# Queries and keys projected ahead of V, the first mixed queries placed between GpSimd's rotation chunks, and the loop over batches written out

## What was changed

On TensorE the order per chunk (queries, V, keys in turns) becomes queries and keys for all four chunks, then V for all four. VectorE and ScalarE follow: all chunks of keys first, then all of V. GpSimd rotates chunk 0, mixes tiles 0 and 1, rotates chunk 1, mixes tile 2, rotates chunk 2, mixes tile 3, rotates chunk 3, and mixes tiles 4 to 6. The four chunks of the transposed input have a buffer each (two of them in `pr`), so all are loaded ahead. The tables of the keys move to the upper half of `AX`. TensorE's wait for the low parts of V moves from the end of the projections to the first turn of tile 0. The hardware loop over batches becomes a loop written out on all engines, so that the batch number is a constant.

```diff
         wv_s = plf[:, KT * 4 * P:KT * (4 * P + DIM)].rearrange("p (k f) -> p k f", k=KT)
-        axf = AX[:, :, :, :, :].rearrange("p t q s n -> p (t q s n)").bitcast(F32)
+        axf = AX[:, TG // 2:TG, :, :, :].rearrange("p t q s n -> p (t q s n)").bitcast(F32)
         cosk, sink = (axf[:, i * NP * CW:(i + 1) * NP * CW].rearrange("p (c n) -> p c n", c=NP) for i in range(2))
-        xT_s = [phf[:, i * KT * CW:(i + 1) * KT * CW].rearrange("p (k n) -> p k n", k=KT) for i in range(2)]
+        prf = pr[:, :, :].rearrange("p a n -> p (a n)")
+        xT_s = [f[:, i * KT * CW:(i + 1) * KT * CW].rearrange("p (k n) -> p k n", k=KT) for f in (phf, prf) for i in range(2)]
         raw = [part(2 * CW).rearrange("p (o n) -> p o n", o=2) for _ in range(2)]
...
         s_w = sem("s_w")
-        s_xT = [sem("s_xT0"), sem("s_xT1")]
+        s_xT = [sem(f"s_xT{c}") for c in range(NC)]
         s_k = sem("s_k")
...
-                sp.dma_start(xT_s[c % 2], xT[b][:, :, c * CW:(c + 1) * CW]).then_inc(s_xT[c % 2], 16)
+                sp.dma_start(xT_s[c], xT[b][:, :, c * CW:(c + 1) * CW]).then_inc(s_xT[c], 16)
             tables()
-            for c in range(2):
+            for c in range(NC):
                 keys_load(0, c)
...
             for b in range(B):
-                sp.wait_ge(s_k, b * (2 * NC) + 4)
-                keys_load(b, 2)
-                sp.wait_ge(s_v, b * (2 * NC) + 4)
-                keys_load(b, 3)
...
                 if b + 1 < B:
-                    for c in range(2):
+                    for c in range(NC):
+                        if c == 2:
+                            sp.wait_ge(s_mp, b * MP + MP_SLOTS)
                         keys_load(b + 1, c)
...
             barrier(g, 1)
-            with g.Fori(0, B) as b:
-                for c in range(NC):
+            for b in range(B):
+                def queries(c):
                     n = slice(c * CW, (c + 1) * CW)
...
                     g.tensor_tensor(Q[:, 1, n], tc, td, ALU.add).then_inc(s_rq, 1)
-                g.wait_ge(s_rq, b * (6 * NC) + 6 * NC)
-                g.wait_ge(s_kp, (b + 1) * (4 * NC))
-                apart(g)
...
-                for t in range(LEAD):
+                def first_tile(t):
                     mixq(0, t, True)
...
                     mixq_low(0, t)
+                queries(0)
+                g.wait_ge(s_rq, b * (6 * NC) + 6)
+                apart(g)
+                for t in range(2):
+                    first_tile(t)
+                queries(1)
+                first_tile(2)
+                queries(2)
+                first_tile(3)
+                queries(3)
+                g.wait_ge(s_rq, b * (6 * NC) + 6 * NC)
+                g.wait_ge(s_kp, (b + 1) * (4 * NC))
+                apart(g)
+                for t in range(TG // 2, LEAD):
+                    first_tile(t)
                 for it in range(NIT):
...
             barrier(a, 1)
-            with a.Fori(0, B) as b:
+            for b in range(B):
                 for c in range(NC):
...
                                      bias=bqk_s[:, f:f + 1]).then_inc(s_raw, 1)
+                    for k, kr in enumerate((kr0, kr1)):
+                        a.wait_ge(s_rk, b * (4 * NC) + 4 * c + 1 + k)
+                        a.activation(KH[:, c % 2 * KT + k, c // 2, :], kr, ACT.Copy,
+                                     scale=KSCALE).then_inc(s_kh, 1)
+                for c in range(NC):
                     if c == 0:
...
                         a.activation(V[:, JC * c + 2 * h:JC * c + 2 * h + 2, :, 0, :], vb[h], ACT.Copy).then_inc(s_vh, 1)
-                    for k, kr in enumerate((kr0, kr1)):
-                        a.wait_ge(s_rk, b * (4 * NC) + 4 * c + 1 + k)
-                        a.activation(KH[:, c % 2 * KT + k, c // 2, :], kr, ACT.Copy,
-                                     scale=KSCALE).then_inc(s_kh, 1)
...
+                    if first and t == 2:
+                        a.wait_ge(s_rq, (b + 1) * (6 * NC))
+                        a.wait_ge(s_rk, (b + 1) * (4 * NC))
+                        a.wait_ge(s_vl, (b + 1) * (2 * NC))
                     mixed(0)
...
-            with v.Fori(0, B) as b:
+            for b in range(B):
                 v.memset(colmax[:, :], LOW).then_inc(s_dv, 1)
...
-                    def v_bias():
-                        for h in range(2):
-                            n_v = b * (2 * NC) + 2 * c + h
-                            v.wait_ge(s_v, n_v + 1)
-                            if c >= 1:
-                                v.wait_ge(s_vl, n_v - 1)
-                            v.tensor_tensor(vb[h].rearrange("p j g d -> p j (g d)"),
-                                            psP[:, h, :].rearrange("p (j d) -> p j d", j=2),
-                                            bv_s[:, :].unsqueeze(1).broadcast_to([P, 2, DIM]),
-                                            ALU.add).then_inc(s_vc, 1)
-                    for work in ((v_bias, rope), (rope, v_bias))[part]:
-                        work()
+                    rope()
                     for k, kr in enumerate((kr0, kr1)):
...
                                                op0=ALU.mult, op1=ALU.subtract).then_inc(s_rk, 1)
+                for c in range(NC):
+                    for h in range(2):
+                        n_v = b * (2 * NC) + 2 * c + h
+                        v.wait_ge(s_v, n_v + 1)
+                        if c >= 1:
+                            v.wait_ge(s_vl, n_v - 1)
+                        v.tensor_tensor(vb[h].rearrange("p j g d -> p j (g d)"),
+                                        psP[:, h, :].rearrange("p (j d) -> p j d", j=2),
+                                        bv_s[:, :].unsqueeze(1).broadcast_to([P, 2, DIM]),
+                                        ALU.add).then_inc(s_vc, 1)
                     for h in range(2):
...
             barrier(pe, 1)
-            with pe.Fori(0, B) as b:
+            for b in range(B):
                 pe.wait_ge(s_w, b * NW_DMA + NW_DMA)
...
                     for half in range(2):
-                        pe.wait_ge(s_xT[half], b * (8 * NC) + 16 * (c // 2) + 16)
+                        pe.wait_ge(s_xT[c // 2 * 2 + half], b * 16 + 16)
                     for f in range(2):
...
                                 mm = pe.matmul(psS[half * HP:(half + 1) * HP, 2 + f, :], wqk_s[:, k, w0:w0 + HP],
-                                               xT_s[half][:, k, :], start=k == 0, stop=k == KT - 1,
+                                               xT_s[c // 2 * 2 + half][:, k, :], start=k == 0, stop=k == KT - 1,
                                                tile_position=(0, half * HP))
...
-                    xc = xT_s[c % 2]
-                    pe.wait_ge(s_xT[c % 2], b * (8 * NC) + 16 * (c // 2) + 16)
+                    xc = xT_s[c]
+                    pe.wait_ge(s_xT[c], b * 16 + 16)
                     for f in range(2):
...
-                    xc = xT_s[c % 2]
+                    xc = xT_s[c]
                     for h in range(2):
...
                 for c in range(NC):
-                    for work in ((queries, values, keys), (keys, queries, values))[c % 2]:
-                        work(c)
+                    queries(c)
+                    keys(c)
+                for c in range(NC):
+                    values(c)
                 pe.wait_ge(s_raw, (b + 1) * (2 * NC))
-                pe.wait_ge(s_vl, (b + 1) * (2 * NC))
                 pe.wait_ge(s_rk, (b + 1) * (4 * NC))
...
                         pe.wait_ge(s_plg, T + 1 + 1)
-                    if not fresh:
+                    if fresh:
+                        pe.wait_ge(s_vl, (b + 1) * (2 * NC))
+                    else:
                         pe.wait_ge(s_ml, T * NC + 2 * hf + 1)
```

## The computation

```python
def attn(x):                                    # (4, 2048, 256)
    q, k, v = split(x @ Wqkv.T + bqkv)          # 16 heads of 16
    q, k = apply_rope(q), apply_rope(k)
    logits = einsum('bhid,bhjd->bhij', q, k) * 16 ** -0.5
    logits = einsum('bhij,gh->bgij', logits, Wpre)
    a = softmax(logits, axis=-1)
    a = einsum('bhij,gh->bgij', a, Wpost)
    return einsum('bhij,bhjd->bhid', a, v) @ Wout.T + bout
x = layernorm(x + attn(x))
x = layernorm(x + soft_moe(x))                  # dispatch, 16 experts, combine
```

## The kernel as it stood

| what | value |
|---|---|
| time, median of 3 | 8314.1 us (8303.17 to 8323.11) |
| profiled execution: its own time | 8313.78 us |
| profiled execution: span | 8311.6 us |
| TensorE matmul busy | 7998.6 us (96%) |
| VectorE busy | 7562.7 us (91%) |
| ScalarE busy | 6886.2 us (83%) |
| GpSimd busy | 6144.5 us (74%) |
| mean granted clock of TensorE | 0.983 |
| instruction queues, bytes moved | 23.97 MB and 5.05 MB |
| all instructions | 450171 |

### Its profile

How to read it: one execution, slowest core, us unless ns; L and a number is a source line. 1 busy time by engine, 2 the same in 40 slices (tenths; PEclk the granted TensorE clock), 3 DMA queues, 4 the chain that set the end, 5 groups by cost and what they waited for, 6 DMA issues and landing times.

```text
span 8311.6 us, 450171 instructions
## 1 busy us (share of the span) xinstructions
PE 7998.6 (96%) x182764; PEld 4651.1 (56%) x182764; DVE 7562.7 (91%) x13142; ACT 6886.2 (83%) x11772; POOL 6144.5 (74%) x12130
## 2 busy tenths in 40 slices
PE   7999999998899999999889999999989999999997
PEld 4555555555555555555545555555555555555554
DVE  7999999997899999999789999999978999999996
ACT  5888888886688898888568888888956988888884
POOL 6777778774677777777477777777747778777873
PEclk9999999998999999999899999999989999999998
DMA  1011111113101111111210111111121011111112
GB/s 53 24 28 26 27 26 28 26 27 91 34 25 26 28 26 26 28 27 26 90 35 25 26 28 26 27 27 27 26 89 36 25 26 28 26 28 26 27 26 92
DMA packets 265760, 284.09 MB, mean 34 GB/s; under 512 B 41088, under 2 KB 252672, under 8 KB 261376
## 3 DMA queue, kind: packets, MB, share of 16 engines
q1 hardware_dynamic: 263680, 255.07, 11.3%
HBM read 78.75 MB, written 39.85 MB: 14 GB/s over the span
## 4 chain that ended last, share of the span: by engine, by line
PE 81%; DVE 8%; issue 7%; POOL 2%; ACT 1%; DVEq 1%; POOLq 0%; DMA 0%; SPq 0%; ACTq 0%
PE psS L1262 53%; PE psP L1281 16%; PE psO L1296 6%; DVE big L900 3%; DVE pl L928 2%; PE psM L1307 2%; DVE spare L889 1%; PE psS L1392 1%; PE psS L1421 1%; PE psM L1322 1%; ACT big L707 1%; PE psS L1223 0%; PE psS L1210 0%; POOL at L488 0%; PE psM L1315 0%
## 5 line engine op out<-in xcount | busy, mean ns | idle before, releaser
L1262 PE MATMUL psS<-KH,AX 64*128 64x512 f16 x32768 | 3929.1, 377 | 52.1 <-DMA AX<-AX 50.1
L707 ACT ACTIVATE big<-psP 128x512 f16<-128x512 f32 x4096 | 2224.6, 596 | 832.0 <-PE psP L1281 829.0
L900 DVE SCALAR_TENSOR_TENSOR big<-psP,big 128x512 f16<-128x512 f32 x4096 | 2615.0, 680 | 182.5 <-ACT big L707 181.8
L688 ACT ACTIVATE pr<-psS,nb 128x1024 f32<-128x1024 f32 x2048 | 2293.5, 1120 | 99.0 <-DVE nb L889 87.3
L1262 PEld LDWEIGHTS psS<-KH,AX 64*128 64x128 f16 x32768 | 1450.2, 94 | 1516.1 <-DMA AX<-AX 51.7
L724 ACT ACTIVATE ph<-pr 128x1024 f16<-128x1024 f32 x2048 | 2169.5, 1059 | 32.4
L928 DVE TENSOR_TENSOR pl<-pr,ph 128x1024 f16<-128x1024 f32 (+1 forms) x2048 | 2121.0, 1036 | 0.0
L1262 PE MATMUL psS<-KL,AX 64*128 64x512 f16 x16384 | 2106.4, 376 | 0.0
L1281 PE MATMUL psP<-rh,ph 64*128 64x64 f16 x32768 | 1671.2, 191 | 87.4 <-DVE big L900 63.0
L1281 PEld LDWEIGHTS psP<-rh,ph 64*128 64x128 f16 x32768 | 1469.9, 95 | 498.8 <-DVE big L900 324.2
L1281 PE MATMUL psP<-rh,pl 64*128 64x64 f16 x32768 | 1668.2, 190 | 4.3 <-issue 3.9
(11 more groups left out here) (139 smaller groups left out, 6494.4 us busy)
## 6 DMA issues: line engine op xcount, KB each, us to landing
AX<-AX SPq DMA_DIRECT2D x2048, 64.0 KB, 2.0
ph<-in_xT SPq DMA_DIRECT2D x16, 512.0 KB, 8.8
xr<-in_x SPq DMA_DIRECT2D x64, 128.0 KB, 2.3
Q<-in_w SPq DMA_DIRECT2D x8, 1024.0 KB, 7.1
out<-V SPq DMA_DIRECT2D x16, 512.0 KB, 3.9
d_x<-x SPq DMA_DIRECT2D x60, 128.0 KB, 2.1
d_xn<-xn SPq DMA_DIRECT2D x60, 128.0 KB, 2.4
d_lg<-lg SPq DMA_DIRECT2D x60, 128.0 KB, 2.0
```

Of the source, the lines that this page charges most:

```text
L688: a.activation(pr[:, p, h * N2:(h + 1) * N2], psS[:, 2 * h:2 * h + 2, :].rearrange("p c n -> p (c n)"), ACT.Exp, bias=nb[:, p, h:h + 1], s ...
L707: a.activation(PT[:, hf * JH:(hf + 1) * JH, :, 0, i0:i0 + HQ], psP[:, ih, :].rearrange("p (j g i) -> p j g i", j=JH, g=H), ACT.Copy, scale ...
L900: v.scalar_tensor_tensor(out=PT[:, js, :, 1, i0:i0 + HQ], in0=psP[:, ih, :].rearrange("p (j g i) -> p j g i", j=JH, g=H), scalar=MDROP, in ...
L1262: mm = pe.matmul(psS[:, 2 * hp + half, :], AX[rows, k8, kq, s_, :], K_[rows, kq, hp, :], start=n == 0, stop=n == len(steps) - 1, tile_posi ...
```

## Forecast, written ahead of the run

TensorE bounds the steady state, VectorE newly the batch starts. About 4 us for scores, 3.3 at the first turn and 1 from the loop give 8.3 us a batch, 33 for four: 8281 us; predicted 8280 us, range 8262 to 8300.

## On the chip

New time over old: 0.9967, so close to no change.

The changed kernel takes 8287.33 us (median of 6, 8282.53 to 8292.09), the kernel before 8316.65 us (median of 6, 8303.17 to 8323.57). The ratio is 0.9967 with a 95% interval of 0.9957 to 0.9977: faster by 29.3 us, or 0.33%. The profiled execution took 8288.1 us with a span of 8286.3 us, 25.3 us under the span before.

The account below looks back on a forecast made before the run.

Parts of the forecast that it names:

- The steady state would not move: In the steady state TensorE is the limit, 497.54 us busy of 500; writing the loop out should change little there.
- Neither wait would be GpSimd's, as it would reach the first weights 10 to 13 us earlier: At each batch start, TensorE's waits of 12.51 and 3.28 us should no longer be GpSimd's, which reaches first-tile weights earlier.
- VectorE would be the new limit: At batch starts VectorE turns all keys, then handles V; same work, ending near 2151 to 2154 instead of 2149.95.
- Scores about 4 us earlier, and 3.3 us at the turn: Per batch, scores start about 4 us earlier and the 3.3 us wait at the first turn goes.
- The written-out loop would bring about 1 us a return: At the restart, where TensorE idled 5.18 us, about 1 us goes, most of it hidden behind VectorE's output rows.
- The sum: About 8.3 us gained a batch, 33 us for four, giving 8281 us; the first batch has no loop-back.
- The other side, VectorE over 12 us slower for keys and V: VectorE beside GpSimd takes over 12 us more, scores start 5 us later per batch: about 8335 us; slower had chance 0.05.

## Afterwards

### Why the prediction was right in its time and wrong in some of its steps

**The measured outcome and its main cause.** The kernel became 29.3 us faster (8316.65 to 8287.33 us), at the starts of the four batches, where 29.7 us of the span went. The cause is the new order of work. GpSimd rotates and mixes the first queries, and before the change it did both late: TensorE stood idle 12.51 us before the first scores and 3.28 us at the first turn, the first use of GpSimd's weights. After it, neither wait is left at the three returns from one batch to the next. With only the order changed, together with the buffers and the moved wait that it needs, and the hardware loops kept, the kernel took 8278.85 us, a ratio of 0.9964 to the kernel before; the whole change has 0.9967. Of the 15.8 us of waits a batch, 7.4 us became gain, since TensorE now waits earlier in the projections, 6.64 and 5.35 us at one return, for VectorE.

**The steady state would not move.** Right within what can be told. TensorE is busy 496.68 us of 500 after and 497.54 before.

**Neither wait would be GpSimd's, as it would reach the first weights 10 to 13 us earlier.** Right at the three returns; in the first batch TensorE still waits 0.87 us for GpSimd at the first turn. Counted from VectorE's aggregation of the last layer norm, the mark between two batches, GpSimd is free for those weights 9.8 us earlier: 6.7 us of it come with the order alone, and 3.1 us with the loops written out. With the order alone 1.69 us of the wait at the turn stayed. The order has two parts: queries projected ahead of V, and tiles mixed between the chunks. With the first part, but all seven first tiles mixed after the chunks, neither wait came back and the kernel took 8295.93 us (0.9978); mixing between the chunks takes another 12.6 us off the starts in the traces, and about 9 us off the time by the two ratios, whose intervals overlap.

**VectorE would be the new limit.** Right for the most part. Scores follow the last V projection without a gap, and V waits up to 5.35 us for VectorE's additions. But behind that wait the V projections ran at a granted clock of 0.57, 6.37 us in place of 3.72, and VectorE then waited 1.90 us for one of them.

**Scores about 4 us earlier, and 3.3 us at the turn.** The sum was nearly right, 7.4 us a batch for 8.3, by errors that cancel in part, which is luck. Against the aggregation scores start 1.9, 4.3 and 1.8 us earlier at the three returns, and 2.8 us in the first batch. With the order alone it was 3.5 to 5.9 us, so the 4 us were right for the order, and the longer output rows below took some of them back. From the first scores to the turn it takes 13.79 us in place of 18.83 at the first return, which is 5.0 us and not 3.3. The other 1.7 us are TensorE's clock: the first scores ran at a granted clock of 0.54 after 12 us without a matmul, and at 1.00 after the change. The rows that showed this, 3.60 us for a group that otherwise takes 1.90, were at hand and were left out of the sum. The Trainium skill ("TensorE: Matmul & The Clock Gate", What's actually happening) says that the default state is throttled and activity releases the throttle; by that rule a stage start that is bridged without idling gains this as well, and the trace agrees.

**The written-out loop would bring about 1 us a return, the rest hidden behind VectorE's output rows.** This is the step that failed in its mechanism. It was worth 0.3 us a return. The restart is 4.2 us earlier on TensorE and 4.4 us on GpSimd, but GpSimd then works beside VectorE's 16 output rows, and these grow from 5.25 to 11.40 us. The prediction took their length as fixed, though it counted on the same effect for the additions. With the loops alone written out, the kernel is slower than before: 8332.15 us, ratio 1.0023. With GpSimd held until the rows were done, they took 5.26 us again, so GpSimd is what stretches them. The kernel took 8282.40 us (0.9962), not distinguishable from the change as it is: VectorE meets GpSimd's first chunk in the keys then. The rows show how the two meet. GpSimd's rotation of a chunk is six operations of 512 columns, and while they run six rows take 1.35 to 1.42 us each; the other ten take 0.40 to 0.48 us. The long rows start in step with GpSimd's operations: at 2089.61, 2090.89 and 2092.16, GpSimd's at 2089.40, 2090.78 and 2092.17. Six rows that are about 1 us longer make up the growth of 6.15 us. The Trainium skill ("SBUF — State Buffer", SBUF: two separate sides) has the pair of ports that VectorE and GpSimd share as an exclusive lock: a VectorE operation in a mode with two ports, or a GpSimd operation, whichever starts first, gets the pair for the whole instruction, and the other fully blocks. The rows agree with that; that they ran in such a mode no run shows.

**The sum.** 33 us were forecast from the four starts, and 29.7 us came from them. Another 4.4 us were lost in the rest of the batches in this pair of traces. The starts in the kernels with loops kept and written out are equal within 0.3 us (319.15 and 318.87 us). Whether written-out loops cost something in the long stretches is open: the rest is 7952.0 to 7953.8 us in the four kernels that have them and 7949.1 and 7940.6 us in the two with the loops kept, but that is one trace each, and the times of the changed kernel with and without the loops do not separate.

**The other side, VectorE over 12 us slower for keys and V.** It did not come: from its first operation of a batch to the end of the last split of V, VectorE needs 46.3 us, where it needed 48.0 before.

### What to carry to other kernels

When an engine on the way to the next stage waits between its pieces, fill the gaps with that stage's first work, and project what it needs ahead of what is needed later; then look for the next limit, here VectorE, before counting the whole wait. Count an idle of some 12 us on TensorE with the slow first matmuls behind it, 1.7 us here. Ask of each engine that will start earlier what it will now run beside. Here GpSimd's earlier start was paid for by VectorE. In the old order of work the earlier restart even went with a kernel slower by 19 us, of which 10.5 us lie in the starts; that GpSimd is the cause was tested in the new order alone.

### What was not expected of the hardware

- VectorE's output rows of 128x256 float32, one source and two per-partition scalars, took 0.41 us each alone and up to 1.42 us beside GpSimd's 128x512 additions and multiplications, one long row for each of six such operations; 16 of them went from 5.25 to 11.40 us. The conflict does not go away with a later start of GpSimd: the rows were back at 5.26 us, and the stretch from VectorE's first operation of the batch to its last addition to V grew from 44.9 to 49.4 us.
- A return of the hardware loop cost TensorE 4.1 us (at three returns 3.7 to 5.3) between the aggregation of the last layer norm and the first projection of the next batch. With the loop written out and nothing else changed, that projection began 0.09 us ahead of the aggregation. Hidden behind VectorE, this was worth 0.3 us a return with the new order of work.
